# Silu attention on 64 stacked rows a head, with keys and queries laid out through DRAM

### What is the reference?

```python
q = split_heads(layernorm(x) @ Wq.T + bq)
k = split_heads(ctx @ Wk.T + bk)
v = split_heads(ctx @ Wv.T + bv)
scores = einsum('bhqd,bhkd->bhqk', q, k) * SCALE
scores = where(mask == 0, -1e9, scores)
out = einsum('bhqk,bhkd->bhqd', silu(scores), v)
x = x + tanh(g_xattn[0]) * (merge_heads(out) @ Wo.T)
```

### What does the change do?

Queries and keys, high and low parts, are written to DRAM and read back in another layout. A head now has 64 rows: four copies of 16 rows that pair high and low keys with high and low queries, so one matmul gives the whole score. A pair of heads shares the 128 rows; its `qd` columns are two blocks of 128 (112 used, the rest zero). A score chunk is two matmuls of 256 columns, each of another pair of heads, where it was two of 448. The query weights are no longer doubled. ScalarE's and GpSimd's spreading of queries is gone; the high and low keys are made in full 128-row operations, two batches ahead. Each batch from the third on is read back once the scores of the batch two before it are done. All engines' programs are unrolled. x is loaded, normalised, turned and projected in two halves. Context and mask loads move from SyncE's queue to GpSimd's, except the first context.

```diff
-        wq, wk, wv = sb("wq", [128, KD, 2 * D]), sb("wk", [128, KD, D]), sb("wv", [128, KD, D])
+        wq, wk, wv = sb("wq", [128, KD, D]), sb("wk", [128, KD, D]), sb("wv", [128, KD, D])
         wo = sb("wo", [128, KD, D])
-        bq, bk = sb("bq", [128, NQ]), sb("bk", [128, KD])
+        bq, bk = sb("bq", [128, KD]), sb("bk", [128, KD])
         bv = sb("bv", [KW, D])
         ctxT = sb("ctxT0", [128, 2, KD, KEYS])
-
-
-        ks = sb("ks0", [128, 2, NQ, KEYS], F32R)
-        kl = sb("kl0", [128, 2, KD, KEYS], F32R)
-        q2 = sb("q2", [128, 2, NQ, B * S], F32R)
-
-
+        PAIRS, HB, WIDE = H // 2, B // 2, 128
+
+
+        khl = sb("khl0", [128, 2, 2, KD, KEYS], F32R)
+        ks = sb("ks0", [128, 2, PAIRS, KEYS], F32R)
+        qs = sb("qs0", [128, 2, KD, B * S], F32R)
+        qd = sb("qd0", [128, 2, H, WIDE], F32R)
...
-        qd = sb("qd0", [128, 2, 2, NQ, HQ, S], F32R)
...
+        def read_queries(eng, b, parts, landed):
+
+            u = b % 2
+            for c in parts:
+                rows = queries_d[c // 2, :, b * S:(b + 1) * S].rearrange("(i a r) n -> a r i n", a=2, r=DH)
+                for a in range(2):
+                    first = 32 * c + DH * a
+                    eng.dma_start(qd[first:first + DH, u, a::2, 0:S].bitcast(F32), rows[a]).then_inc(landed, 16)
...
+                def store_keys(b):
+                    u = b % 2
+                    sp.wait_ge(kl_done, KD * (b + 1))
+                    sp.dma_start(keys_d[b].rearrange("a (k p) n -> p (a k) n", p=128),
+                                 khl[:, u, :, :, :].rearrange("p a k n -> p (a k) n").bitcast(F32)).then_inc(keys_out[u], 16)
+
+                def store_queries(half):
+                    sp.wait_ge(ql_copied, KD * (half + 1))
+                    cols = slice(half * 4 * S, (half + 1) * 4 * S)
+                    sp.dma_start(queries_d.rearrange("a (k p) n -> p (a k) n", p=128)[:, :, cols],
+                                 qs[:].rearrange("p a k n -> p (a k) n")[:, :, cols].bitcast(F32)).then_inc(queries_out, 16)
+
+                def read_keys(b):
+                    u = b % 2
+                    sp.wait_ge(keys_out[u], 8 * (b - u) + 16)
+                    for c in range(4):
+                        sp.dma_start(ks[32 * c:32 * c + 32, u, :, :].bitcast(F32),
+                                     keys_d[b, c % 2].rearrange("(i r) n -> r i n", r=32)).then_inc(ks_in[u], 16)
+
+                store_queries(0)
+                store_keys(0)
+                sp.wait_ge(queries_out, 16)
+                sp.wait_ge(qd_zero, 1)
+                read_queries(sp, 0, (0, 1), qd_in[0])
+                read_keys(0)
+                store_keys(1)
+                store_queries(1)
+                read_queries(sp, 1, range(4), qd_in[1])
+                read_keys(1)
+                for b in range(2, B):
+                    store_keys(b)
+                    sp.wait_ge(score_done, C * (b - 1))
+                    sp.wait_ge(queries_out, 16 * (b // HB + 1))
+                    read_keys(b)
+                    read_queries(sp, b, range(4), qd_in[b % 2])
...
-                def spread_low(b, u):
-
-                    for g in range(NQ):
-                        above(pool, score_done, C * (b - 1))
-                        q = q2[:, 1, g, b * S:(b + 1) * S] if isinstance(b, int) else q2[:, 1, g, bass.ds(b * S, S)]
-                        pool.tensor_tensor(qd[:, u, 1, g, :, :], spread_over(q, 1, HQ),
-                                           spread_over(m.const[:, C_HEADQ:C_HEADQ + HQ], 2, S), ALU.mult).then_inc(qdl_done, 1)
...
+                pool.wait_ge(row_stat, B)
+                load_inputs(1)
+                load_mask(0)
+                pool.dma_start(wo[:], d["L0_xattn_WoT"].rearrange("(k p) n -> p k n", p=128)).then_inc(wo_in, 16)
+                pool.wait_ge(queries_out, 16)
+                pool.wait_ge(qd_zero, 1)
+                read_queries(pool, 0, (2, 3), qd_first)
+                load_inputs(2)
+                load_mask(1)
+                load_later_weights()
+                for b in range(2, B):
+                    load_mask(b)
+                    if b + 1 < B:
+                        load_inputs(b + 1)
...
+                for half in range(2):
+                    ts = slice(half * HB, (half + 1) * HB)
+                    act.dma_start(m.x[:, ts, :], d["x"][ts].rearrange("b s n -> s b n")).then_inc(x_in[half], 16)
+                    if half == 0:
+                        act.dma_start(m.const[:, 0:C_TRI], d["const"][:, 0:C_TRI]).then_inc(const_in, 16)
+                        act.dma_start(wq[:], d["L0_xattn_WqT"].rearrange("(k p) n -> p k n", p=128)).then_inc(wq_in, 16)
...
+                def high_queries(half):
+                    for c in range(KD):
+                        act.wait_ge(q_done, KD * half + c + 1)
+                        act.activation(qs[:, 0, c, half * 4 * S:(half + 1) * 4 * S], m.bank[5 + c][:, 0:4 * S],
+                                       ACT.Identity, bias=bq[:, c:c + 1]).then_inc(qh_copied, 1)
+
+                def high_keys(b):
+                    u = b % 2
+                    above(act, keys_out[u], 8 * (b - u))
                     for k in range(KD):
                         act.wait_ge(k_done, KD * b + k + 1)
-                        for a in range(2):
-                            rows = slice(64 * a, 64 * a + 64)
-                            ins = act.activation(ks[rows, u, 2 * k + a, :], m.bank[3 + k][rows, 0:KEYS], ACT.Identity, bias=bk[rows, k:k + 1])
-                        ins.then_inc(kh_done, 1)
-
-                def spread_high(b, u):
-                    above(act, score_done, C * (b - 1))
-                    q = q2[:, 0, :, b * S:(b + 1) * S] if isinstance(b, int) else q2[:, 0, :, bass.ds(b * S, S)]
-                    for j in range(HQ):
-                        ins = act.activation(qd[:, u, 0, :, j, :], q, ACT.Copy, scale=m.const[:, C_HEADQ + j:C_HEADQ + j + 1])
-                    ins.then_inc(qdh_done, 1)
-
-                copy_turned(act, m, m.bank[0:2], turned, turned_copied)
-                high_keys(0, 0)
-
-                act.wait_ge(g_in, 32)
-                act.activation(m.gates[:], m.graw[:], ACT.Tanh).then_inc(gates_done, 1)
+                        act.activation(khl[:, u, 0, k, :], m.bank[3 + k][:, 0:KEYS], ACT.Identity, bias=bk[:, k:k + 1]).then_inc(kh_done, 1)
...
+                half_deviations(0)
+                half_turned(0)
+                half_deviations(1)
+                act.wait_ge(bqk_in, 32)
+                high_queries(0)
+                half_turned(1)
+                high_keys(0)
+                high_queries(1)
+                act.wait_ge(warm_done, 1)
                 act.activation(warm[:], m.graw[:, 0:1], ACT.Silu)
-                for n in range(2 * NQ):
-                    act.wait_ge(q_done, n + 1)
-                    act.activation(q2[:, 0, n % NQ, (n // NQ) * 4 * S:(n // NQ + 1) * 4 * S], m.bank[n % 3][:, 0:4 * S],
-                                   ACT.Identity, bias=bq[:, n % NQ:n % NQ + 1]).then_inc(qh_copied, 1)
-                    if n == NQ:
-                        act.wait_ge(qh_copied, NQ)
-                        spread_high(0, 0)
-
-                def silu_batch(b, u):
+                high_keys(1)
+
+                def silu_batch(b):
                     for c in range(C):
                         act.wait_ge(score_done, C * b + c + 1)
                         above(act, pv_done, G * b + c // KT - 1)
-                        act.activation(attn[:, c % AR, :, :], m.bank[c % 3][:KW, 0:4 * S].rearrange("p (j n) -> p j n", j=4),
+                        act.activation(attn[:, c % AR, :, :], m.bank[c % 3][:KW, :].rearrange("p (j n) -> p j n", j=4)[:, :, 0:S],
                                        ACT.Silu, scale=SCALE).then_inc(silu_done, 1)
-                        if c == 2 * KT - 1 and not known(b, B - 1):
-                            high_keys(b + 1, 1 - u)
-                            spread_high(b + 1, 1 - u)
-                pairs(act, silu_batch)
+                        if c == KT and b + 2 < B:
...
+                def low_keys(b):
+                    u = b % 2
+                    for k in range(KD):
+                        dve.wait_ge(kh_done, KD * b + k + 1)
+                        dve.scalar_tensor_tensor(out=khl[:, u, 1, k, :], in0=m.bank[3 + k][:, 0:KEYS], scalar=bk[:, k:k + 1],
+                                                 in1=khl[:, u, 0, k, :].bitcast(F32), op0=ALU.add, op1=ALU.subtract).then_inc(kl_done, 1)
...
-                def low_keys(b, u):
-                    for k in range(KD):
-                        dve.wait_ge(kh_done, KD * b + k + 1)
-                        for a in range(2):
-                            rows = slice(64 * a, 64 * a + 64)
-                            ins = dve.scalar_tensor_tensor(out=kl[rows, u, k, :], in0=m.bank[3 + k][rows, 0:KEYS], scalar=bk[rows, k:k + 1],
```

(219 more changed lines are left out.)

114 lines of the change are left out of this document (50 added, 64 removed).

### What does the profiler show before the change?

How to read it: one execution, slowest core, us unless ns; L and a number is a source line. 1 busy time by engine, 2 the same in 40 slices (tenths; PEclk the granted TensorE clock), 3 DMA queues, 4 the chain that set the end, 5 groups by cost and what they waited for, 6 DMA issues and landing times. The chain is left out here.

```text
span 711.7 us, 14124 instructions
## 1 busy us (share of the span) xinstructions
PE 635.7 (89%) x4587; PEld 488.5 (69%) x4588; DVE 391.8 (55%) x1095; ACT 315.0 (44%) x864; POOL 109.3 (15%) x113
## 2 busy tenths in 40 slices
PE   3879999988898999999999957889999988996997
PEld 2456766666446999998999934558888774324775
DVE  3377888775522222222222225748988873796665
ACT  1666666642320222222222212369999883563000
POOL 2363322202170100000000056010100100400000
PEclk9999999997899899999999996999999998998999
DMA  7172111029621255559555188566897800300000
GB/s 212 45 214 59 54 54 53 23 66 343 239 90 36 90 181 178 205 180 322 192 184 199 48 186 235 163 209 117 167 164 134 175 3 0 134 1 0 20 13 19
DMA packets 65301, 89.11 MB, mean 125 GB/s; under 512 B 19374, under 2 KB 58436, under 8 KB 64996
## 3 DMA queue, kind: packets, MB, share of 16 engines
q1 hardware_dynamic: 54274, 60.23, 31.2%
q10 hardware_dynamic: 8194, 20.79, 8.8%
q0 software_dynamic: 2784, 7.48, 3.6%
HBM read 67.47 MB, written 17.94 MB: 120 GB/s over the span
## 5 line engine op out<-in xcount | busy, mean ns | idle before, releaser
L1011 PE MATMUL bank<-xgT,w 128*128 128x128 f32 x1008 | 119.5, 280 | 5.6 <-issue 5.6
L1011 PEld LDWEIGHTS bank<-xgT,w 128*128 128x128 f32 x1008 | 118.1, 196 | 9.2 <-issue 8.4
L967 ACT ACTIVATE gel_e<-bank,b 128x128 f32<-128x128 f32 x126 | 39.5, 364 | 139.5 <-PE bank L1011 139.5
L987 DVE SCALAR_TENSOR_TENSOR act_e<-bank,b,gel_e 128x128 f32<-128x128 f32 x126 | 38.4, 346 | 100.3 <-ACT gel_e L967 100.3
L1245 ACT ACTIVATE ys<-xn,least 112x375 f32<-112x375 f32 x128 | 76.5, 601 | 2.1 <-DVE least L1332 1.7
L1332 DVE CUSTOM_DVE_ANT_0 xn<-bank,bias 112x375 f32<-112x375 f32 x128 | 65.3, 544 | 13.8 <-PE bank L1447 12.4
L535 DVE TENSOR_TENSOR attn<-attn,keep 125x448 f32<-125x448 f32 x96 | 63.7, 724 | 11.3 <-ACT attn L505 11.0
L1454 PE MATMUL bank<-const,ys 112*125 112x112 f32 x384 | 61.8, 270 | 1.1 <-ACT pT L1235 0.7
L1454 PEld LDWEIGHTS bank<-const,ys 112*125 112x125 f32 x384 | 58.9, 188 | 3.4 <-ACT ys L1245 1.4
L505 ACT ACTIVATE attn<-bank 125x448 f32<-125x448 f32 x96 | 45.2, 545 | 29.6 <-PE bank L633 29.4
L1019 PE MATMUL bank<-w,act_e 128*128 128x256 f32 x252 | 57.9, 379 | 0.0
(11 more groups left out here) (236 smaller groups left out, 1006.4 us busy)
## 6 DMA issues: line engine op xcount, KB each, us to landing
w<-in_L_ffn_We ACTq DMA_DIRECT2D x10, 1536.0 KB, 6.7
ks<-keys SPq DMA_DIRECT2D x32, 375.0 KB, 6.9
w<-in_L_ffn_We SPq DMA_DIRECT2D x12, 768.0 KB, 5.9
ctxT<-in_ctxT SPq DMA_DIRECT2D x16, 375.0 KB, 3.8
keys<-khl SPq DMA_DIRECT2D x8, 750.0 KB, 7.2
xg<-zeros SPq DMA_DIRECT2D x7, 512.0 KB, 10.2
qd<-queries SPq DMA_DIRECT2D x64, 56.0 KB, 7.5
w<-in_L_ffn_We SPq DMA_DIRECT2D x2, 1536.0 KB, 9.8
```

The source lines that it names most:

```text
L967: ins = act.activation(gel[:, c, i, :], m.bank[c][:, (2 + i) * SLOT:(3 + i) * SLOT], ACT.Gelu, bias=m.b1[:, u, HM + 2 * c + i:HM + 2 * c + ...
L987: ins = dve.scalar_tensor_tensor(out=act_e[:, 2 * c + i, :], in0=m.bank[c][:, i * SLOT:(i + 1) * SLOT], scalar=m.b1[:, u, 2 * c + i:2 * c ...
L1011: mm = pe.matmul(m.bank[c][:, i * SLOT:(i + 1) * SLOT], m.w1[:, u, k, part * 128:(part + 1) * 128], m.xgT[:, k, :], start=k == 0, stop=k = ...
```

### How long did it take before?

| quantity | value |
|---|---|
| median of 3 runs | 710.33 us (708.87 to 710.5) |
| profiled execution, its time | 713.37 us |
| profiled execution, its span | 711.7 us |
| PE busy over the span | 635.7 us (89%) |
| DVE / ACT / POOL busy | 391.8 / 315.0 / 109.3 us |
| DMA traffic | 89.11 MB, mean 125 GB/s |
| `ks<-keys`, softmax attention | 32 issues of 375 KB, 6.9 us to landing |
| `qd<-queries`, softmax attention | 64 issues of 56 KB, 7.5 us to landing |

### What was predicted before the run?

It took the phase to change from TensorE-bound to DMA-bound at 14.2 us a batch. Seven periods save 10 us, the start 2, later weights cost about 4: net 8 off 710.3, so 702 us, range 690 to 714.

### Did it help?

Slower: a run takes 2.1% more time than it did.

The changed kernel takes 725.5 us (median of 4 runs, 723.13 to 728.36) against 710.41 us before (median of 4, 708.87 to 717.67). The ratio is 1.0213, with a 95% interval of 1.0166 to 1.0259: it is slower by about 15 us. The profiled execution's span is 726.5 us, 14.8 us longer than before.

A forecast was written before the change was run, and what follows sets the result against it.

The forecast's parts named there:

- the first rounds lose about 4 us to the later weights: First rounds of the phase: 2.9 MB of later weights sharing the DMA engines were to cost about 4 us.
- a round of 14.6 us of DMA work: Each batch's key store, read-back and context, if nothing overlaps: 14.6 us of DMA, 11.3 us of it reads, mask included.
- The rounds and the start: Phase's savings: seven further periods save 1.5 us each, 10 us together, and the start saves 2 us.
- the forecast of 8 us less: Whole kernel: net saving of 8 us from 710.3 us, giving 702 us, with everything after the phase unchanged.
- Engines alone would allow 12.3 us a batch: Each batch: TensorE, VectorE and ScalarE with their reduced work would alone allow about 12.3 us, against 15.68 before.
- The saving in TensorE's busy time: Score matmuls of each batch: 24 of 448 columns become 24 of 256, saving about 1.9 us of TensorE.
- A batch of 14.2 us under DMA load: Each batch's period when DMA-bound, taken as 14.2 us with two queues sharing, against 15.68 us before.
- First scores near 36 us: Phase start: halved rows and 256 query columns pay for two DRAM round trips; first scores near 36 us, from 38.14.
- The strongest way to the other side: Phase: reads overlap nothing, rounds take 16 us, opening late; ends about 4 us later, kernel 714 us; slower overall given 0.21.

### Why was the prediction wrong?

The prediction was 702 us, faster; measured were 725.5 us, slower. It saw rightly that the DMA engines go from nearly idle to nearly full, but that is half of the mechanism: a batch that doesn't wait still runs at TensorE's own 14.15 us, and what the transfers cost comes as single waits, the first of them 15.0 us long. Three terms of its sum were mis-sized. The rows below are lengths in us, read from one profiled execution of each kernel: from the first scores to the output projection of batch 0, the next five batches, and from there to the last residual; then the time at which the phase ends.

```
                                                start   five batches   rest    end
before                                          18.55      78.45      24.25   159.39
the change                                      34.08      76.70      26.21   175.11
 weights for later stages behind all reads      20.75      74.62      26.41   159.73
 the same weights spread over batches 2 to 7    20.73      85.43      25.70   170.29
 no reads for batches 2 to 7                    32.80      71.32      20.35   162.20
 no such reads, and those weights last          20.62      71.62      20.38   150.76
```

**The main cause.** The 2.9 MB of weights for later stages go through the 16 DMA engines beside the stores and reads of the first batches, and TensorE stands 15.0 us for the keys of batch 1. The stretch up to the first output projection is 15.5 us longer than before, which is nearly all of the 15.7 us that the phase lost. Before, the same weights passed in 15 us with the engines at a share of 0.87, then the share fell to 0.18, and TensorE's only wait for keys was 2.1 us. With those weights alone moved behind the last read, the kernel took 713.97 us (ratio 1.0035 to the kernel before, interval 0.9997 to 1.0073) instead of 725.5, TensorE's wait for the keys of batch 1 fell from 15.0 to 3.1 us, and the phase ended 15.4 us earlier.

**The step that failed most** was "the first rounds lose about 4 us to the later weights": it is 15.4 us. The prediction had a round of 14.6 us of DMA work beside 14.2 us of batch, and had no slack left in which 2.9 MB could go. It still priced them as a local disturbance instead of adding them to a full stretch. Spread over six batches they still cost 10.6 us, nearly all of it in the five batches (85.43 against 74.62), so moving them within the reads' stretch doesn't make them free. But full batches behind the burst aren't needed for the loss either: with the reads of batches 2 to 7 left out, the weights in one burst cost 11.4 us (162.20 less 150.76), as TensorE's order is fixed and its batches of 14.15 us, 12.99 of them busy, have too little slack to make up a wait. How the 15.4 us divide into bytes and burst depends on which of the two is taken away first. In the burst some 12 us of traffic at 340 to 420 GB/s pass ahead of batch 1's reads; then TensorE stands idle for 15 us, comes back at a lower clock (mean granted 0.65 of 2.4 GHz in the wait, 0.78 in the 15 us behind it) and takes 1.64 us for six score matmuls that take 0.97 at the full clock.

**The rounds and the start** were to give back 12 us (seven periods of 1.5 and 2 at the start). With the weights out of the way the phase still ended at 159.73 us, 0.3 us later than before, so these terms were off by 12.3 us, as much as the weights were (11.4); together that is the 23.7 us between the forecast of 8 us less and the 15.7 us more of the phase. The next three paragraphs take them apart.

**Engines alone would allow 12.3 us a batch**: measured 14.15 us, with the reads out of the way and in batches that didn't wait. The saving in TensorE's busy time was sized roughly right (about 1.9 us predicted, 14.56 less 12.99 = 1.57 us measured). But the 12.3 us were added up from issue intervals, and the busy time before, 14.56 us less 1.9, already says 12.7 us without any wait. What remained is 1.16 us of waits, of which 0.88 us is TensorE standing for the mask product in every batch. So each batch saves 1.53 us at best. The smaller work of VectorE (12.96 to 9.93 us) and ScalarE (10.29 to 6.70), which weren't the limit, didn't bring the period nearer to 12.3.

**A batch of 14.2 us under DMA load** was taken although the prediction's own transfers add up to 14.6 us. Measured over five batches it is 15.3 us in the changed kernel and 14.9 with the later weights behind all reads, against 15.7 before: a saving of 0.4 and 0.8 us a batch and not 1.5. The reads of batches 2 to 7 cost the phase 9.0 us where the weights come last (159.73 less 150.76), 6.0 of them in the last stretch, where batch 7's scores wait 4.9 us. A batch without reads keeps the DMA engines busy 0.29 x 14.15 = 4.1 us, where the prediction put the store and the context at 3.3 and counted the mask elsewhere; the pair of batches from 97.12 to 129.01 us keeps them busy about 15.9 us each (1.03 x 17.73 and 0.96 x 14.16 us, halved). The reads therefore take about 11.8 us of it, counted in packet times, which can overlap. No run puts all transfers on one queue, so what the two queues give isn't measured. The Trainium skill, DMA: Bandwidth & Descriptors, section Issuing engines are not separate DMA queues, says that transfers from any engine end up on the same 16 DMA engines and interleave. The traces agree: with nothing moved but the weights that GpSimd issues, SyncE's eight reads of queries for batch 1 took 9.6 us to issue instead of 16.0, and TensorE's wait for the keys that SyncE reads next fell from 15.0 to 3.1 us.

**First scores near 36 us**: measured 38.12, as before. The queries' first half was on its way to DRAM at 19.07 us, but the keys were stored at 23.59 us, read from 28.44 us and used at 38.12: 14.5 us for the round trip through DRAM. That it ate what the halves and the narrower projection had gained is argued; no run shows the gain by itself. The round trip also left TensorE idle for 6.6 us before its first scores, and it began them at a granted clock of 0.50 (38.12 to 41.20 us), the lower of its two levels: the first eight matmuls of the next key projection took 4.03 us where they took 2.69 before. In the changed kernel the wait of 15.0 us behind hides this.

**The strongest way to the other side** was named rightly (nothing overlaps, a round of 16 us) and priced at 714 us, 4 us over the time before. Its own figures give more: 7 rounds of 16 us are already 2 us over 7 of 15.68, and the 2.9 MB, at the 375 GB/s that it used for a store, come on top with 8 us. That sum, 710.3 + 2 + 8, would have put this case near 720 us, outside the range given (690 to 714).

What stays open is why the reads run at 150 to 240 GB/s with the engines full, when weights and stores run near 400. Their rows are 448 or 1,500 bytes and land on 16 or 32 partitions each; no run here separates the two. It is also open how much of the remaining waits is capacity. A batch's reads are issued only when all scores of the batch two before are done, as there are two buffers, and even in a batch with a mean share of 0.95 (82.97 to 97.12 us) the engines stood nearly idle for about 1 us until those reads were issued at 84.31 us. A third buffer, or smaller reads issued earlier, was not tried.

### What carries over to other kernels?

When a change moves work from a compute engine to the DMA engines, add up all transfers of the stretch, those too that were free until now, each at the rate that rows show for its shape, and compare the sum with the stretch's length before pricing any single wait. Once the engines are nearly full, a transfer that nobody waits for still costs time, here 10.6 us spread and 15.4 us in a burst for 2.9 MB, so send it where they are idle: the same weights behind the last read gave back about 11.5 us of kernel time. Keep transfers that gate the next step ahead of bulk on the same queue: with the same weights issued just ahead of a context, TensorE stood 23.0 us for that context and the kernel took 735.8 us.

### What did the hardware show that was not expected?

- SyncE's issues can themselves be held up: eight small reads took 16.0 us to issue behind two stores (1.6 MB) and beside the burst of weights. In later batches of the same kernel they took 3.8 to 5.1 us, with the DMA engines just as busy (shares of 0.95 to 1.03), so busy engines alone don't explain it; a backlog ahead is what differs. With the weights out of the way, the same eight took 9.6 us; with the weights as they were and only the 0.9 MB query store moved behind them, 7.5 us. Whatever follows on that queue starts late, and in the changed kernel these were the keys.
- A transfer issued by GpSimd behind bulk can land late: with 2.9 MB of weights issued just before, the context of batch 3, issued at 63.80 us, landed after 17.5 us and let TensorE start at 81.33 us, while the contexts of later batches of the changed kernel land in 4.7 us (median), at a DMA share just as high. Whether it waited in GpSimd's queue or for its share of the engines isn't separated.
